# Second-layer row sums on GpSimd for two chunks, earlier projection moves and full-height energies

## The diff under test

In the first layer the projections' matmuls and ScalarE's moves sit at other blocks, `qs` holds the high part in its upper and the low part in its lower 64 rows for every tile, and both energy matmuls of a tile use all 128 rows. At the handover the ones rows are set during the first layer's last blocks, and the row maxima are reduced twice instead of reduced and cast. In the second layer the pairs for chunk 2 are kept for their maxima alone, GpSimd sums `prob` for chunks 1 and 2, DVE adds the two halves of the sum before TensorE sums over the keys, and chunks 1 and 2 are scaled and added later. The pair for the next chunk runs twice in steps 5 and 10, none precedes the chunk, and the turned rows use a bank of the energies.

```diff
@@ -72,10 +72,11 @@
 MOVE_AT = 4
 SHARES_AT = BLOCKS - AHEAD + 6
 FOLD_AT = 2 * P
-WO_AT = {BLOCKS - 18: 0, BLOCKS - 13: 3, BLOCKS - 11: 4, BLOCKS - 9: 5, BLOCKS - 7: 6, BLOCKS - 5: 1, BLOCKS - 3: 2}
+ONES_AT = BLOCKS - AHEAD + 2
+WO_AT = {BLOCKS - 18: 0, BLOCKS - 13: 3, BLOCKS - 12: 4, BLOCKS - 8: 5, BLOCKS - 6: 6, BLOCKS - 4: 1, BLOCKS - 2: 2}
 WO_ORDER = list(WO_AT.values()) + [NC - 1]
 WO_BANK = {0: 2, 3: 4, 4: 6, 5: 4, 6: 6, 1: 4, 2: 6, NC - 1: 2}
-WO_MOVE_AT = {BLOCKS - 6: 3, BLOCKS - 4: 4, BLOCKS - 2: 5, BLOCKS - 1: 6}
+WO_MOVE_AT = {BLOCKS - 10: 3, BLOCKS - 8: 4, BLOCKS - 6: 5, BLOCKS - 4: 6}
 WO_SLOT = {3: 0, 4: 1, 5: 2, 6: 3}
 X1_ORDER = [0, 1, 2, NC - 1, 3, 4, 5, 6]
...
 WIDTHS = NC // 2
 GROUP = TPC * WIDTHS
 LEAD = GROUP + 2
 ROWS_AT = 14
-FIRST_SUM_AT = PAIRS + 1
-FIRST_OUT_AT = PAIRS + 6
-Z_ORDER = [1, 0, 2, 3]
+DOUBLE = (5, 10)
+def pairs_of(step):
+    if step >= ROWS_AT:
+        return [g for g in [step + LEAD] if g < QC * GROUP]
+    first = GROUP + step + len([d for d in DOUBLE if d < step])
+    return [first, first + 1] if step in DOUBLE else [first]
+SUMMED = 2
+SUM_AT = 1
+OUT_AT = (6, 8)
+Z_ORDER = [0, 2, 1, 3]
 def z_count(n):
     return Z_ORDER.index(n) + 1
+def summed_at(step, after):
+    n, u = divmod(step, PAIRS)
+    return n - 1 if u == after and 1 <= n <= SUMMED else None
 BQK0, BQK1, BO0, BV1, G0, G1, BV0, BQK0S, NPC = 0, 1, 2, 4, 6, 7, 8, 9, 10
@@ -201,7 +224,10 @@
             pass
         att = sb("att", [P, N], F32)
-        zacc = att[:, 0:WIDE]
+        def zacc(n):
+            return att[:, n * 3 * WIDE:(n * 3 + 1) * WIDE]
         zrow = att[:, 2 * WIDE:3 * WIDE].rearrange("p (s n) -> p s n", s=2)
         raw = att[:, WIDE:2 * WIDE].rearrange("p (h n) -> p h n", h=CT)
...
@@ -444,15 +471,20 @@
                 sp.dma_start(zrow[:, n % 2, :],
                              z_dram[n].rearrange("q t -> (q t)").partition_broadcast(P)).then_inc(z_in, 16)
-            z_over(1)
-            z_over(0)
-            for n in range(QC):
-                if n >= 1 and n + 1 < QC:
-                    z_over(n + 1)
+            def store(n):
                 for k in range(CT):
                     sp.wait_ge(y_ready, n * CT + k + 1)
                     sp.dma_start(out[:, n, k, :], xs[:, n, k, :]).then_inc(out_stored, 16)
+            z_over(0)
+            z_over(2)
+            store(0)
+            z_over(1)
+            store(1)
+            z_over(3)
+            store(2)
+            store(3)
             sp.wait_ge(out_stored, 16 * QC * CT)
@@ -518,12 +550,9 @@
                 dst = energy_banks(i)
                 for j in range(2):
                     t = 2 * u + j
-                    mm(dst[:, j, :], qs[:, t * P:(t + 1) * P], ks[:, cols(n)], start=True, stop=False)
-                for j in range(2):
-                    t = 2 * u + j
-                    rows = slice(j * D0, (j + 1) * D0)
-                    last = mm(dst[:, j, :], qs[rows, t * P:(t + 1) * P], k0lo[rows, cols(n)],
-                              start=False, stop=True)
+                    for k0 in (ks, k0lo):
+                        last = mm(dst[:, j, :], qs[:, t * P:(t + 1) * P], k0[:, cols(n)],
+                                  start=k0 is ks, stop=k0 is k0lo)
                 last.then_inc(s0_energy, 1)
             def turn_max(n):
@@ -684,12 +713,6 @@
                         first_unit(i, j)
                     if n == NC - 3 and t == 1:
                         project_qk1(NC - 1)
-                    if n == NC - 1 and t == 1:
-                        pe.wait_ge(p1_vhi, NC - 1)
-                        if not values_on_pool(NC - 2):
-                            pe.wait_ge(*values_done(NC - 2))
-                        pair(GROUP, 6)
             project_qk1(0)
@@ -720,28 +743,30 @@
                           start=u == 0 and j == 0 and part is phi and lo == 0,
                           stop=u == PAIRS - 1 and j == 1 and part is plo)
-            def step_pair(step):
-                g = step + LEAD
-                if g < QC * GROUP:
-                    pe.wait_ge(pair_free, g - GROUP)
-                    if step == FIRST_SUM_AT:
-                        pe.wait_ge(s1_sum, PAIRS)
-                        for q in range(TPC):
-                            for half in range(2):
-                                start = half * BANK + q * P
-                                last = mm(ps[:, 6, q:q + 1], zacc[:, start:start + P], ones[:],
-                                          start=half == 0, stop=half == 1)
-                        last.then_inc(first_sum, 1)
-                        pe.wait_ge(z_recip, z_count(0))
-                    pair(g, 6)
+            def step_pair(g):
+                if g == GROUP:
+                    pe.wait_ge(p1_vhi, NC)
+                elif g <= SUMMED * GROUP:
+                    pe.wait_ge(pair_max, g - GROUP)
+                else:
+                    pe.wait_ge(pair_free, g - SUMMED * GROUP)
+                pair(g, 6)
+            def sum_over_keys(n, bank):
+                pe.wait_ge(sum_halves, n + 1)
+                for q in range(TPC):
+                    last = mm(ps[:, bank, q:q + 1], zacc(n)[:, q * P:(q + 1) * P], ones[:], start=True, stop=True)
+                last.then_inc(sum_keys, 1)
             products = ((phi, 0), (phi, 1), (plo, 0))
             def chunk1(n, final):
                 for u in range(PAIRS):
                     step = n * PAIRS + u
+                    pairs = pairs_of(step)
+                    spare = 2 * (u % 2)
                     if u + 1 < PAIRS or not final:
                         if step == 0:
@@ -749,6 +774,8 @@
                         if step >= 1:
                             pe.wait_ge(s1_prob, step)
+                        if summed_at(step, SUM_AT + 1) is not None:
+                            pe.wait_ge(z_recip, z_count(n - 1))
                         if u + 1 == PAIRS:
                             pe.wait_ge(rows_in, n + 2)
...
@@ -781,20 +808,19 @@
                         for j in range(2):
                             for k in range(CT):
                                 last = attend1(u, n, part, lo, j, k)
-                            if part is phi and lo == 0 and j == 0 and u != ROWS_AT:
-                                step_pair(step)
+                            if part is phi and lo == 0 and j == 0 and pairs:
+                                step_pair(pairs[0])
                         if part is phi and lo == 0 and u == ROWS_AT and not final:
-                            pe.wait_ge(pair_free, (n + 1) * GROUP)
-                            turn_rows(n + 1, 6)
+                            pe.wait_ge(s1_prob, step + 1)
+                            turn_rows(n + 1, spare)
+                        if part is phi and lo == 1 and summed_at(step, SUM_AT) is not None:
+                            pe.wait_ge(s1_prob, step + 1)
+                            sum_over_keys(n - 1, spare)
                     last.then_inc(s1_av, 1)
-                    if u == ROWS_AT and not final and step + LEAD < QC * GROUP:
-                        pe.wait_ge(rows_in, n + 2)
-                        step_pair(step)
+                    if len(pairs) == 2:
+                        step_pair(pairs[1])
             turn_rows(0, 4)
-            pe.wait_ge(pair_free, 1)
-            pair(GROUP + 1, 6)
             pe.wait_ge(rows_in, 1)
             pe.wait_ge(unit_free, UNITS)
...
@@ -828,10 +850,8 @@
                 if piece == QK_LO:
                     act.wait_ge(p0_qk, n + 1)
-                    q = ps[0:D0, qk_bank(n), :].rearrange("p (t o q) -> p t o q", o=2, q=P)
-                    for odd in range(2):
-                        nc.scalar.activation(tiles_of(n, odd)(qs[odd * D0:(odd + 1) * D0, :]), q[:, :, odd, :],
-                                             ACT.Identity, bias=pc[0:D0, BQK0:BQK0 + 1])
+                    nc.scalar.activation(qs[0:D0, cols(n)], ps[0:D0, qk_bank(n), :], ACT.Identity,
+                                         bias=pc[0:D0, BQK0:BQK0 + 1])
                     for half in (0, D0):
                         last = nc.scalar.activation(ks[half:half + D0, cols(n)], ps[D0:P, qk_bank(n), :],
                                                     ACT.Identity, bias=pc[D0:P, BQK0:BQK0 + 1])
...
@@ -957,11 +977,10 @@
                 if n + 3 < NC:
                     input1(n + 3)
                 round_values1(n)
-            sum_pair(GROUP, 6)
             def insert_rows(n):
                 act.wait_ge(rows_t, n + 1)
-                nc.scalar.copy(qs[K1:K1R, cols(n)], ps[0:2, 6, :]).then_inc(rows_in, 1)
+                nc.scalar.copy(qs[K1:K1R, cols(n)], ps[0:2, 2 * (ROWS_AT % 2), :]).then_inc(rows_in, 1)
             def exp1(u, n):
@@ -976,13 +995,12 @@
                 if step >= SLOTS:
                     act.wait_ge(s1_lo, step - SLOTS + 1)
-                if SLOTS <= step < PAIRS + SLOTS:
+                if SLOTS <= step < SUMMED * PAIRS + SLOTS:
```

(145 more changed lines are left out.)

## The computation

```python
# layer 0: q, k, v have 64 channels
energy = einsum('bcn,bcm->bnm', q, k)
att = softmax(energy.reshape(b, hw * hw), axis=-1).reshape(b, hw, hw)
out = einsum('bcm,bmn->bcn', v, att)
x = gamma0 * conv1x1(out, Wo, bo) + x
# layer 1: q, k have 32 channels, v has 256
energy = einsum('bdi,bdj->bij', q, k)
attention = softmax(energy, axis=-1)
out = einsum('bcj,bij->bci', v, attention)
x = gamma1 * out + x
```

## The kernel as it stood

| what | value |
|---|---|
| time, median of 3 runs | 675.4 us (673.58 to 675.49) |
| the profiled execution: its own time, and span of the slowest core | 676.81 us, 675.0 us |
| spans of the eight cores | 664.4 to 675.0 us |
| TensorE (PE) busy | 615.4 us, 91% |
| DVE busy | 542.5 us, 80% |
| ScalarE (ACT) busy | 473.7 us, 70% |
| GpSimd (POOL) busy | 334.4 us, 50% |
| 100 to 150 us (first layer): PE, DVE, ACT, POOL busy | 47.03, 49.38, 39.89, 47.25 us |
| 300 to 340 us (end of the first layer) | 31.82, 34.58, 31.07, 15.59 us |
| 400 to 430 us (start of the second layer's chunks) | 20.07, 19.10, 13.08, 12.57 us |
| 430 to 470 us (chunk 1) | 39.84, 40.00, 31.02, 24.52 us |
| 510 to 550 us (chunk 2) | 38.74, 28.02, 32.20, 0.00 us |
| 590 to 630 us (chunks 3 and 4) | 38.90, 24.67, 29.10, 0.00 us |

### Its profile

The page is one execution under the profiler, slowest core; times in us unless marked ns, Lnnn a source line. Parts: engine busy times, 40 slices in busy tenths (PEclk is TensorE's granted clock), DMA queues, the critical chain, the costliest instruction groups (busy, mean ns, idle before and its releaser), DMA issues.

```text
span 675.0 us, 7062 instructions; the slowest of 8 cores (664.4 to 675.0 us)
## 1 busy us (share of the span) xinstructions
PE 615.4 (91%) x2510; PEld 428.7 (64%) x2510; DVE 542.5 (80%) x626; ACT 473.7 (70%) x663; POOL 334.4 (50%) x162
## 2 busy tenths in 40 slices
PE   4998999999999999997888894999899999999997
PEld 2664655555555555554446783777678777887885
DVE  3897899999999999999749985799867667666334
ACT  4985678686877777778737543778667877886553
POOL 0852799999999999994204553466500000000000
PEclk9997799999999999999889896899899999999999
DMA  8100000000000000005100000000010001001000
GB/s 231 69 2 1 0 1 0 1 0 0 1 0 1 0 1 0 1 0 194 56 0 1 1 0 1 0 1 0 1 31 15 17 2 48 0 1 47 1 0 33
DMA packets 5363, 12.85 MB, mean 19 GB/s; under 512 B 1232, under 2 KB 1488, under 8 KB 5328
## 3 DMA queue, kind: packets, MB, share of 16 engines
q1 hardware_dynamic: 5328, 12.40, 6.2%
HBM read 10.29 MB, written 2.11 MB: 18 GB/s over the span
## 4 chain that ended last, share of the span: by engine, by line
DVE 45%; PE 43%; issue 8%; ACT 2%; DMA 1%; DVEq 0%; SPq 0%; ACTq 0%
PE ps L718 20%; DVE plo L1197 13%; DVE ring_values L1129 7%; DVE xs L1129 6%; DVE plo L1324 5%; DVE unit_neg L1234 3%; DVE prob L1129 3%; PE ps L712 3%; PE ps L544 3%; PE ps L618 3%; PE ps L472 3%; PE ps L521 2%; PE ps L564 2%; PE ps L525 2%; PE ps L671 2%
## 5 line engine op out<-in xcount | busy, mean ns | idle before, releaser
L544 PE MATMUL ps<-phi,v_low 128*128 128x512 f32 x256 | 117.5, 459 | 15.5 <-DVE plo L1197 15.1
L1324 DVE TENSOR_TENSOR plo<-prob,phi 128x1024 fp32r<-128x1024 f32 x64 | 99.3, 1553 | 38.0 <-ACT prob L981 38.0
L544 PE MATMUL ps<-plo,v_low 128*128 128x512 f32 x256 | 101.3, 396 | 0.0
L1234 DVE TENSOR_REDUCE unit_neg<-ps 128x1 f32<-128x1024 f32 x48 | 58.6, 1221 | 43.0 <-PE ps L618 43.0
L974 ACT ACTIVATE phi<-ps 128x1024 fp32r<-128x1024 f32 x64 | 65.5, 1023 | 38.2 <-PE ps L712 38.2
L521 PE MATMUL ps<-ks,qs 128*128 128x512 f32 x256 | 85.0, 414 | 1.7 <-DVE v_low L1096 1.5
L544 PEld LDWEIGHTS ps<-phi,v_low 128*128 128x128 f32 x256 | 48.7, 190 | 55.3 <-DVE plo L1197 34.0
L940 ACT ACTIVATE ps<-ps,unit_neg 128x1024 f32<-128x1024 f32 x48 | 52.2, 1088 | 36.0 <-DVE unit_neg L1234 36.0
L718 PE MATMUL ps<-phi,v_low 128*128 128x512 f32 x256 | 71.4, 403 | 1.4 <-ACT phi L974 1.4
L718 PE MATMUL ps<-phi,v_high 128*128 128x512 f32 x256 | 71.0, 403 | 0.0
L525 PE MATMUL ps<-v_low,qs 64*128 64x512 f32 x256 | 65.4, 507 | 0.0
(11 more groups left out here) (146 smaller groups left out, 1256.9 us busy)
## 6 DMA issues: line engine op xcount, KB each, us to landing
xs<-x_in SPq DMA_DIRECT2D x16, 512.0 KB, 5.7
y_out<-xs SPq DMA_DIRECT2D x8, 256.0 KB, 2.0
att<-z_dram SPq DMA_DIRECT2D x4, 256.0 KB, 4.3
att<-w_parts SPq DMA_DIRECT2D x1, 384.0 KB, 12.6
att<-w_parts SPq DMA_DIRECT2D x1, 256.0 KB, 7.0
wo0s<-w_o SPq DMA_DIRECT2D x1, 128.0 KB, 12.2
ident<-identity SPq DMA_DIRECT2D x1, 64.0 KB, 8.2
z_dram<-rzg SPq DMA_DIRECT2D x4, 2.0 KB, 1.4
```

The lines of the kernel that those rows point to most:

```text
L544: last = mm(ps[:, n % 2, :], v0[:, 2 * u + j, :], part[:, i % SLOTS, j * BANK:(j + 1) * BANK], start=u == 0 and j == 0 and part is phi, st ...
L1234: nc.vector.tensor_reduce(unit_neg[:, g // GROUP % 2, i, w:w + 1], ps[:, bank:bank + 2, :].rearrange("p k n -> p (k n)"), AX.X, ALU.max, n ...
L1324: nc.vector.tensor_tensor(plo[:, u % SLOTS, :], prob[:, u % SLOTS, :], phi[:, u % SLOTS, :].bitcast(F32), ALU.subtract).then_inc(s1_lo, 1)
```

## Expected

The prediction put the gain mainly in TensorE's waits for ScalarE, with DVE and GpSimd bounding the first layer's middle. Terms 5 + 6 + 4 + 1 - 3 = 13 us took 675.4 to about 662 us, range 654 to 670.

## On the chip

Run time went down by 3.1%.

The kernel takes 654.58 us (median), before 675.44 us beside it: a ratio of 0.9694, with a 95% interval of 0.967 to 0.9718. That is 20.8 us less, where 13 us were forecast.

A forecast was written before the change was run, and what follows sets the result against it.

The forecast's parts named there:

- first two places: End of the first layer, 5 us off, and handover with the second layer's first steps, 6 us off: TensorE waits for ScalarE.
- The first layer's end: Moves four blocks earlier let projections find their banks free; about 6 us of excess, 5 taken off since other waits stay.
- Handover and first steps: Between layers: early ones, a reduce replacing the cast, no chunk 2 pair sums; energies 5 us earlier, ramp saves 2; 6 taken.
- The turn and the double steps: End of chunk 1: a free bank and double steps remove the 1.62 us wait, half clock and smaller later waits; 4 us.
- The projections: Fewer operations in the first projections give 1 us.
- The full-height energies: First layer's middle: bound by DVE (49.4 of 50 us busy) and GpSimd, so they give nothing there.
- GpSimd's sums in chunk 2: Second layer: they stretch DVE's subtraction, beside about 4 us of scaling and adding on DVE; 3 us of cost.
- the forecast's worst case: Chunk 2: saturated DVE makes TensorE wait about 1 us times 16, with half clock, giving 679 us; slower had chance 0.03.

## Afterwards

### Why the prediction was right, and where it was wrong

The forecast was 662 us, 13 us less; 654.6 us were measured, 20.8 us less. Its direction and its first two places were right, and the main cause of the measured outcome is these two places: **TensorE no longer waits for ScalarE's moves at the end of the first layer (9.8 us on the slowest core), nor for the row maxima and the pairs' sums between the layers (11.8 us); each wait had been paid twice, as idle time and as half clock behind it.** The first is shown by a run: with the old tables of projections and moves put back alone, the kernel took 664.0 us, some 9 us more, and the stretch from the first layer's eighth maximum to the reciprocal of the sum 39.8 to 43.1 us instead of 32.9. The second is read from the traces alone. The third part is a fall of the clock at 57 us that the forecast did not see.

- **The first layer's end, forecast 5 us, measured 8 to 10.** The mechanism was right, the term was too small. The forecast called the excess of two idle times (2.39 and 2.19 us) and of the matmuls behind them (3.10 and 3.57 us where 1.88 is undisturbed) "about 6 us" and took some off "because other waits stay"; those four numbers give 7.5. The waits for the moves were 5.9 us, three and not two, and all of them went; the clock of the stretch rose from 0.92 to 1.00 and took 4.0 us off the same 107 matmul instructions. The waits for DVE, 2.0 us, stayed as they were, and needed nothing taken off.
- **Handover and first steps, forecast 6 us, measured 11.8 on the slowest core.** 2.2 us came from row maxima to rows, 5.0 us from the rows to step 0's exponential (the second layer has 64 steps, each marked by the start of ScalarE's first exponential), and another 4.6 us by step 3 (15.2 us from step 0 to step 3 before, 10.6 after). TensorE's waits for ScalarE's sums of pairs were 7.7 us there and none after, and the mean clock rose from 0.66 to 0.87. What went are the pairs ahead of the first steps: with GpSimd summing chunk 1 alone and ScalarE exponentiating pairs in the first steps again, but none ahead of them, steps 0 to 3 still took 9.6 to 10.4 us. No run puts the pairs ahead of the steps back, so the 9.6 us behind the rows' cast rest on the traces. The step that was wrong in its reason: the fill of the ones was to make DVE's cast slow. In the trace before, the fill ended at 407.42 us and the cast ran from 407.58 to 409.88; what ran beside it was GpSimd's subtraction for the values, which ended at 409.86. With that subtraction back ahead of GpSimd's sums and the cast back, the cast took 1.07 us and again ended 0.02 us after the subtraction; with GpSimd idle, later in the kernel before, the same cast took 0.17 us. The Trainium skill, in the page "SBUF — State Buffer", section "Who interferes with whom", says that a DVE cast can take the pair of ports that it shares with GpSimd, that whoever comes first keeps the pair for its whole instruction, and that a DVE reduce never contends on this chip. The trace agrees: the casts end with GpSimd's operation, and the reduces of the pairs beside GpSimd's sums take 1.21 us, the same as without.
- **The turn and the double steps, forecast 4 us, measured nothing in sum.** The failed step is "with a free bank and the double steps I take 4". The turn is the step at a chunk's end in which the row maxima become two rows of `qs`; a double step runs two pairs. The turn's step fell from 6.68 to 4.23 us, but a step behind a double one in the same chunk rose from 3.71 to 7.61 us: DVE's subtraction, 2.68 us long beside GpSimd's sum, stood ahead of the second pair's maximum, the next pair needed the bank that this maximum was still reading, and TensorE waited 2.06 us and then had half its clock. In chunk 3, with GpSimd idle, the double steps cost nothing. From step 3 to step 17 it was 58.5 us before and 59.0 after.
- **The projections, forecast 1 us.** The mean over the cores to the first chunk's maximum went from 58.1 to 56.8 us, as forecast; the cores differ by 2 us and more among themselves.
- **The full-height energies, forecast nothing.** This is the step that was missing. Steady work was indeed unchanged (211.8 and 212.1 us for six chunks). But between DVE's maxima of the first and the second chunk cores 1, 2 and 6 took 40.4 us before and at most 35.8 after, and these three, with spans of 673.1 to 675.0 us, set the time. Their granted clock was 0.50, the 1.2 GHz level, for 17 us from 57 to 59 us on, where core 0 had 1.00 to 70 us. I read the steady middle and not the stretch ahead of it, and only the slowest core. Of the 16 profiled cores with half-height energies (kernel before, and after with them put back) four took 40.4 us; of the 48 with full height, in six kernels, none took more than 35.8. Full height alone, in the kernel before, took 2.6 us off: 670.4 us, ratio 0.9961 (0.9928 to 0.9995) to the kernel before run beside it. The Trainium skill, "TensorE: Matmul & The Clock Gate", section "What's actually happening", says that the clock is set by how busy the engine has lately been. The runs fit it in part: the fall comes at an idle stretch of 1.0 us, but on some cores only, and with full height the same idle stretch is 1.2 us and brings no fall. Why half-height products let the fall come and last is not shown by them.
- **GpSimd's sums in chunk 2, forecast 3 us of cost, measured 7.7, and paid back in chunk 1.** With the sums for chunk 1 alone, chunk 2 took 62.4 us instead of 70.1. The cost is not the wait in every step that the forecast's worst case had: nearly all steps kept 3.73 to 4.03 us. Some 5.6 of the 7.7 us are one collision, in two steps that took 7.81 and 5.27 us: DVE's add of chunk 1's output, 0.75 us alone, took 2.76 us beside GpSimd, the pair's maximum and exponential came late, TensorE waited 3.80 us and then had half its clock. The rest is mostly about 0.3 us in every second step. But the kernel with the sums for chunk 1 alone lost 2.8 to 7.1 us in chunk 1, where ScalarE had the pairs again, and took 654.0 us in all. What the change is named after is worth nothing that can be measured.
- **Chunk 4, forecast nothing, measured 2.7 us of loss.** The small operations on the denominators had moved behind DVE's subtraction, right ahead of its reading of the output banks. Put ahead of the subtraction again, together with a late fill of the ones in a stage far away, they let the stretch from the last row maxima to the end fall from up to 68.7 us to 66.2 us at most, and the kernel took 653.3 us.

Summed on the slowest core: 25.4 us were won ahead of the second layer's steps and 2.9 us lost in them. So the 662 us lay 7 us too high because both places of waiting were sized too small and the fall of the clock was left out; the turn's 4 us and the larger cost in chunk 2 went the other way.

### What to carry to other kernels

Price a wait of TensorE at its idle time plus what the matmuls behind it lose while the clock is at its lower level: here 5.9 us of waits cost 9.8. Before sizing a change, lay the cores side by side by stretches of work, since the slowest core's extra may be in a stretch that the others pass at full clock. And when an operation moves to GpSimd, look for the DVE operations with two SBUF inputs and the casts that will run beside it, and for what stands next on DVE behind them: here that cost one chunk 7.7 us, and the work that ScalarE was spared gave another 2.8 to 7.1.

### What the runs showed of the hardware

- On cores with the same program, a wait of TensorE of about 1.0 us, 55 to 59 us after the start, left the clock at 2.4 GHz on 12 cores and went with a fall to 1.2 GHz on 4, for 17 us, although TensorE was busy 5.00 of 5 us from 60 to 65 and from 65 to 70 us. This was seen only where half of the energy matmuls used 64 rows; on 48 cores without such matmuls the same wait was 1.2 us and none fell at it.
- The two 64-row matmuls of a block gained nothing: in the kernel before, they start together, 0.32 us after the matmul ahead, and the matmul behind them starts 0.43 us later, 0.75 us in all; three steps between full-height matmuls at full clock take 0.70 (0.23 to 0.24 each).
- A cast of 128 x 4 elements took 0.17 us with GpSimd idle, and 2.30 and 1.07 us beside GpSimd's subtraction, ending both times 0.02 us after it; a reduce that writes the same four elements took 0.17 us.
